# Gated message passing on a graph: four VectorE operands of the edge pass move from SBUF to PSUM

**Profiler page.** The page is one execution under the profiler, slowest core; times in us unless marked ns, Lnnn a source line. Parts: engine busy times, 40 slices in busy tenths (PEclk is TensorE's granted clock), DMA queues, the critical chain, the costliest instruction groups (busy, mean ns, idle before and its releaser), DMA issues. The chain is left out here.

```text
span 3690.5 us, 55780 instructions
## 1 busy us (share of the span) xinstructions
PE 2613.4 (71%) x16586; PEld 2242.2 (61%) x16587; DVE 2119.9 (57%) x4946; ACT 892.8 (24%) x1215; POOL 1853.5 (50%) x1687
## 2 busy tenths in 40 slices
PE   3999999996999955655665665555655655655655
PEld 2777777775777755555555555555555555555553
DVE  8999999984221164544544544544544544544557
ACT  2555555551000021111111111111111111111111
POOL 4000000002000037777777777777777777777774
PEclk6999999997999977777777777777777777777777
DMA  2333333335777623333333333333333333333320
GB/s 76 156 141 139 150 146 139 145 152 190 254 255 259 227 69 84 85 82 83 85 82 83 85 82 83 85 82 83 85 82 83 85 83 83 84 83 84 83 75 27
DMA packets 171124, 416.86 MB, mean 113 GB/s; under 512 B 67711, under 2 KB 127424, under 8 KB 153674
## 3 DMA queue, kind: packets, MB, share of 16 engines
q1 hardware_dynamic: 93706, 257.76, 18.9%
q0 software_dynamic: 77376, 158.57, 16.7%
HBM read 299.78 MB, written 116.41 MB: 113 GB/s over the span
## 5 line engine op out<-in xcount | busy, mean ns | idle before, releaser
L531 POOL DMA_INDIRECT room<-hidden_table,idx x1612 | 1736.6, 1077 | 504.6 <-issue 504.6
L772 PE MATMUL psum<-w_edge_sb,ea_sb 128*128 128x192 f32 x3232 | 1013.4, 501 | 884.4 <-DVE room L1353 882.8
L772 PEld LDWEIGHTS psum<-w_edge_sb,ea_sb 128*128 128x128 f32 x3232 | 940.3, 314 | 912.6 <-DVE room L1353 895.8
L1353 DVE TENSOR_TENSOR room<-room,psum 128x768 f32<-128x768 f32 x404 | 367.4, 951 | 1045.0 <-DMA room<-hidden_table,idx 1045.0
L615 PE MATMUL psum<-x,room 128*128 128x291 bf16 (+1 forms) x6664 | 922.3, 287 | 12.3 <-DVE x L1165 12.3
L615 PEld LDWEIGHTS psum<-x,room 128*128 128x128 f16 x6664 | 648.6, 97 | 202.2 <-DVE x L1165 12.6
L882 ACT ACTIVATE room<-room 128x768 f32<-128x768 f32 x404 | 340.7, 844 | 1613.0 <-DVE room L1353 1608.9
L853 ACT CAST room<-psum 128x784 f16<-128x784 f32 x544 | 435.0, 813 | 344.7 <-PE psum L608 344.7
L1081 DVE TENSOR_SCALAR okey<-iota_key,key_now 128x392 f16<-128x392 f16 (+2 forms) x1632 | 435.7, 334 | 0.5 <-PE psum L608 0.5
L608 PE MATMUL psum<-okey,ol 128*128 128x392 f16 (+2 forms) x2720 | 400.5, 281 | 40.6 <-DVE okey L1081 40.6
L505 POOL TENSOR_TENSOR x_nm<-x_nm,t 128x672 f32<-128x672 f32 x4 | 8.1, 2016 | 788.5 <-DVE t L1159 788.5
(11 more groups left out here) (154 smaller groups left out, 974.0 us busy)
## 6 DMA issues: line engine op xcount, KB each, us to landing
counts<-room SPq DMA_DIRECT2D x68, 1568.0 KB, 5.2
room<-counts SPq DMA_DIRECT2D x68, 1568.0 KB, 6.5
ea_sb<-in_ea SPq DMA_DIRECT2D x202, 128.0 KB, 2.3
room<-hidden_table,idx POOLq DMA_INDIRECT x1612, 2.8
hidden_table<-room SPq DMA_DIRECT2D x7, 672.0 KB, 3.5
idx<-in_src SPq DMA_DIRECT2D x202, 4.0 KB, 1.6
out_nodes<-room SPq DMA_DIRECT2D x7, 336.0 KB, 2.7
room<-in_dst SPq DMA_DIRECT2D x1, 808.0 KB, 5.0
```

Of the source, the lines that this page charges most:

```text
L531: pool.indirect_dma_start(hid[:, k, t, 0:D2], None, hidden_table, bass.IndirectOffsetOnAxis(ap=idx[:, k, t:t + 1].bitcast(U32), axis=0),). ...
L772: mm = nc.tensor.matmul(pre_ps[h][:, t, :], ea_sb[:, k, h * P:h * P + P], w_edge_sb[:, t, :], start=True, stop=True)
L1353: nc.vector.tensor_tensor(part, part, pre_ps[h], ALU.add).then_inc(pre_added, 1)
```

**Starting point.**

| | before |
|---|---|
| median of 3 runs, us | 3693.45 (3692.48 to 3693.96) |
| profiled execution: time, us | 3692.39 |
| profiled execution: span, us | 3690.5 |
| TensorE matmul busy | 2613.4 us (71%) |
| VectorE busy | 2119.9 us (57%) |
| GpSimd busy | 1853.5 us (50%) |
| ScalarE busy | 892.8 us (24%) |
| mean granted TensorE clock | 0.813 of full speed |

**Reference program.**

```python
edge_input = jnp.concatenate([x[src], edge_attr], axis=-1)
messages = _gelu(edge_input @ mW1 + mb1) @ mW2 + mb2
gates = jax.nn.sigmoid(_gelu(edge_input @ gW1 + gb1) @ gW2 + gb2)
aggregated = jax.ops.segment_sum(messages * gates, dst, num_segments=x.shape[0])
combined = jnp.concatenate([x, aggregated], axis=-1)
update = _gelu(combined @ uW1 + ub1) @ uW2 + ub2
h = x + update
...
return (h - mu) * jax.lax.rsqrt(var + 1e-05) * ln_g + ln_b
```

**Patch.** The column numbers `iota` and the gate weights `w_gate2` are copied once into PSUM bank 5, ahead of the third pass. The gate product is written to PSUM (banks 6 and 7) in place of SBUF and reduced from there; the 0/1 matrix is written to PSUM bank 6, over the product, and read from there by `weigh`. Because the two share a bank, VectorE waits for the reduce before it builds the matrix, and, but for the first group, for the weighting of the group before ahead of the gate product. The weighted matrix `hot` stays in SBUF, since TensorE reads it.

```diff
--- before.py
+++ after.py
@@ -168,9 +168,7 @@
         out_nm = within(0, NT * D).rearrange("p (t f) -> p t f", f=D)
         at3 = RING * GT * HW
         hot = within(at3, GT * W).rearrange("p (t w) -> p t w", t=GT)
-        hot01 = within(at3 + GT * W, GT * W).rearrange("p (t w) -> p t w", t=GT)
-        prod = within(at3 + 2 * GT * W, GT * D).rearrange("p (t f) -> p t f", t=GT)
-        at4 = at3 + 2 * GT * W + GT * D
+        at4 = at3 + GT * W
         xT = within(at4, NP)[0:D, :]
         at5 = at4 + NP
         hid_nm = within(at5, C * D2).rearrange("p (c f) -> p c f", c=C)
@@ -215,6 +213,12 @@
         pre_ps = [psum[:, 1 + 2 * h:3 + 2 * h, :].rearrange("p b (t n) -> p (b t) n", t=2)[:, :, 0:D2]
                   for h in range(2)]
         slots = psum[:, :, :].rearrange("p b (s n) -> p (b s) n", n=P)
+
+
+        iota_ps = psum[:, 5, 0:W]
+        w_gate2_ps = psum[:, 5, W:W + D]
+        prod_ps = slots[:, 24:24 + GT, 0:D]
+        hot01_ps = psum[:, 6, 0:GT * W].rearrange("p (t w) -> p t w", t=GT)
         turned = slots[:, 0:C, :]
         turned_x = slots[:, 8:8 + C, :]
         hid_ps = psum[:, 4:8, :].rearrange("p b (t n) -> p (b t) n", t=2)[:, 0:C, 0:D2]
@@ -246,6 +250,7 @@
         s_cleared = sem("s_cleared")
         s_inv = sem("s_inv")
         s_shift = sem("s_shift")
+        s_in_psum = sem("s_in_psum")
         s_bias_rows = sem("s_bias_rows")
 
         class Split:
@@ -1289,7 +1294,11 @@
             for register in (more, wides):
                 dve.reg_mov(register, 0)
 
-            over_tiles = iota[:, 0:W].unsqueeze(1).to_broadcast([P, GT, W])
+            dve.wait_ge(node2.copied, NC)
+            nc.vector.tensor_copy(iota_ps, iota[:, 0:W]).then_inc(s_in_psum, 1)
+            nc.vector.tensor_copy(w_gate2_ps, w_gate2_sb[:, :]).then_inc(s_in_psum, 1)
+            dve.wait_ge(s_in_psum, 2)
+            over_tiles = iota_ps.unsqueeze(1).to_broadcast([P, GT, W])
 
             def over_window(a):
                 return a.unsqueeze(2).to_broadcast([P, GT, W])
@@ -1297,7 +1306,7 @@
             def match(ps, g):
 
 
-                nc.vector.tensor_tensor(hot01[:, :, :], over_tiles,
+                nc.vector.tensor_tensor(hot01_ps, over_tiles,
                                         over_window(local[:, bass.ds(g, 1), :].rearrange("p g t -> p (g t)")),
                                         ALU.is_equal).then_inc(ps.matched, 1)
 
@@ -1355,11 +1364,14 @@
             def gate_products(g, k):
 
                 dve.wait_ge(hidden_done, 2 * g + 2)
-                nc.vector.tensor_tensor(prod[:, :, :], hid[:, k, :, 0:D],
-                                        w_gate2_sb[:, :].unsqueeze(1).to_broadcast([P, GT, D]), ALU.mult)\
+                if not is_first(g):
+                    dve.wait_ge(pass3.hot_set, g)
+                nc.vector.tensor_tensor(prod_ps, hid[:, k, :, 0:D],
+                                        w_gate2_ps.unsqueeze(1).to_broadcast([P, GT, D]), ALU.mult)\
                     .then_inc(gate_prod, 1)
                 dve.wait_ge(gate_prod, g + 1)
-                nc.vector.tensor_reduce(gate_dot[:, :], prod[:, :, :], AX_X, ALU.add).then_inc(gate_dotted, 1)
+                nc.vector.tensor_reduce(gate_dot[:, :], prod_ps, AX_X, ALU.add).then_inc(gate_dotted, 1)
+                dve.wait_ge(gate_dotted, g + 1)
                 match(pass3, g)
 
             def weigh(g):
@@ -1368,7 +1380,7 @@
                 nc.vector.tensor_scalar(gate[:, :], gate_tanh[:, :], 0.5, 0.5, ALU.mult, ALU.add).then_inc(gate_set, 1)
                 dve.wait_ge(pass3.matched, g + 1)
                 dve.wait_ge(gate_set, g + 1)
-                nc.vector.tensor_tensor(hot[:, :, :], hot01[:, :, :], over_window(gate[:, :]), ALU.mult)\
+                nc.vector.tensor_tensor(hot[:, :, :], hot01_ps, over_window(gate[:, :]), ALU.mult)\
                     .then_inc(pass3.hot_set, 1)
 
             add_node_part(0, 0, 0)
```

**After the run.**

| | before | after |
|---|---|---|
| median, us | 3693.7 (4 runs) | 3484.73 (3484.12 to 3485.17, 4 runs) |
| span of the profiled execution, us | 3690.5 | 3482.9 |
| VectorE busy, us | 2119.9 | 2121.3 |
| TensorE matmul busy, us | 2613.4 | 2608.6 |
| GpSimd busy, us | 1853.5 | 1642.5 |

A forecast was written before the change was run, and what follows sets the result against it. The prediction took GpSimd issuing gathers to bound the third pass: (1.077 - 0.95) x 1612 = 205 us go, and 3693.5 - 205 = 3488.5 us. It predicted 3488 us, range 3473 to 3535.

The forecast's parts named there:

- The limit and the sum: Third pass: GpSimd's gather issue is the limit; all gathers fall to 0.95 us, saving 205 us, a group taking 10.0 us.
- VectorE's slack: Third pass: VectorE works 5.43 us per group; added waits and PSUM-write costs, a few tenths, fall into its idle time.
- The operands as the cause: Third pass: three of eight gathers take 1.28 to 1.41 us beside operations whose operands all lie in SBUF.
- the gate product, and the reduce after it: Third pass: first of three places said to lengthen a gather, the others being the match and the weighting.
- strongest rival: Third pass: any long VectorE operation starting just before gathers delays them; nothing gained, 3696 us; within 0.2% had chance 0.05.
- The price of one delay: Third pass: one of three delays staying was said to lose a third of the gain, 68 us.
- partial case: Third pass: an operand or output left in SBUF still disturbs GpSimd, one delay stays, 68 us lost, 3557 us.

**Why the prediction was right, and where its steps were not.**

**The cause of the gain.** In the third pass GpSimd issues 1612 gathers back to back and sets the time of each group. Before the change three gathers of eight took 1.11 to 1.43 us instead of 0.95, and each of them started inside a VectorE operation with two inputs in SBUF. After it all but the very first take 0.96 us or less: GpSimd's busy time in them fell from 1736.6 to 1525.2 us, by 211 us, and the kernel by 209 us, from 3693.7 to 3484.73 us. With only the gate weights of the product read from SBUF again, and all else as changed, the kernel took 3545.86 us, 60.5 us more than a run on the same chip in which the product kept them in PSUM (there the match's constant was back in SBUF, and delayed nothing), and one gather of eight was long again. For each of the three operations the gathers at one and the same place can be compared: 0.4 to 0.6 us into the product they took 1.22 to 1.35 us before the change and 0.95 us after it; 0.22 us into the match 1.28 us before it and 0.95 us with nothing but the column numbers in PSUM; about 0.20 us into the weighting 1.31 us before it and 0.95 us in the changed kernel with the product's weights back in SBUF.

**The limit and the sum: right.** The prediction took GpSimd's issuing of gathers as what bounds the pass, all of the mean excess of 1.077 over 0.95 us as removable, and so 205 us for 1612 gathers and a group of 10.0 us. Measured were 209 us and 9.98 us per group.

**VectorE's slack: right.** It forecast that added waits and writes to PSUM would vanish in idle time. VectorE's wait for gathered rows went from 1045.0 to 662.5 us in all and stayed well above zero; writing the product to PSUM moved it from 952 to 955 ns. GpSimd never waited for a free row of the buffer that it gathers into: all its idle time between gathers is still issue time (504.6 us before, 505.3 us after). The waits and the moved outputs brought nothing either: with the outputs in SBUF, no added wait and only the two constants in PSUM the kernel took 3481.64 us, against 3485.34 us on the same chip for the changed kernel with one constant back.

**The operands as the cause: right, but the reduce was wrongly counted in.** The prediction named "the gate product, and the reduce after it". With only the two constants moved the reduce still read SBUF, and in 199 groups a gather started inside it and took 0.95 us. In the trace before, too, the gather that overlapped product and reduce ended 0.81 us after the product's end, while the reduce was running. One SBUF input is harmless here; two are not. The forecast's strongest rival, that any long VectorE operation delays gathers whatever its operands, falls with the gathers that start at the same place in the same operation and are long or not by where one input lies. The prediction also spoke of large operands, and size is not what counts: the match's two inputs are 64 column numbers and eight targets in each partition, both read over and over for its 512 elements, and it stopped 199 gathers.

The gather beside the match took 1.28 us while both inputs lay in SBUF, and 0.95 us at the same offset of 0.22 us with one of them in PSUM. The Trainium skill's page "SBUF — State Buffer", section "Who interferes with whom", says that a VectorE instruction with two SBUF inputs contends with a GpSimd instruction that reads SBUF, and one with at most one SBUF input, outside the two-port modes, with none; the trace agrees in both halves. The same section infers that a two-input `tensor_tensor` does not stall the generation of DMA descriptors. The gathers here, whose indices lie in SBUF, were stalled beside just that, 1.11 to 1.43 us against 0.95, and the measurement decides. That the stopped step is the read of those indices fits, but no run here shows it.

**The price of one delay: wrong.** The prediction's partial case said that if one of three delays stayed, a third of the gain, 68 us, would be lost and the time be 3557 us, as if each operation carried its own price. The thirds themselves were there: before the change the delays beside product, match and weighting add up to 68, 67 and 75 us. But they don't go one by one. A gather is stopped only when it starts inside such an operation; it then ends 0.80 to 0.84 us after the operation's end, and so shifts all later ones. So the weighting, left with both inputs in SBUF, cost next to nothing, three long gathers of 1612, when the two constants were in PSUM (3481.64 us, with 3686.19 for the kernel before on that chip). Moving the gate weights alone, with match and weighting as they were, gave 210.1 us, the entire gain (3483.59 us against 3693.66). Moving the column numbers alone took away two delays and gave 142.9 us. Putting the product's weights back in the changed kernel cost 60.5 us and not 68, as the gather then starts 0.52 us into the product and waits only 0.30 us. The three thirds were a chain: the product's delay pushed the next gather into the match, and that one's the third into the weighting.

**What to carry to other kernels.**

Where GpSimd issues gathers back to back and sets the pace, look in the timeline at the VectorE operations inside which its long gathers start, and count their inputs in SBUF, small repeated ones too; one small constant read from PSUM can free the queue at almost no cost to VectorE (955 ns for the product, against 952). Price such a collision by where the starts fall, not by the count of operations: remove the first of a chain and measure before moving more. Such a gain holds as long as the phase holds: the version with one operand moved reached the same time, but its match and weighting still delay a gather that starts inside them. Four of its 1612 gathers did, and took 1.45 to 1.47 us.

**What the runs showed of the hardware that was not expected.**

- A delayed gather ended 0.80 to 0.84 us after the end of the VectorE operation, for all three operations and in each of the six kernels that had any, whether it had started 0.40 or 0.60 us before that end. The 0.13 us by which this is less than a free gather's 0.95 us fits work that the gather had done before it was stopped, but no run shows it.
- The edge is sharp. Some 500 gathers started 0.01 to 0.13 us before an operation with two SBUF inputs, in the kernels with both operands back in SBUF or only one in PSUM, and none was delayed; one that started 0.02 us after its beginning was not either; five that started 0.04 or 0.05 us after it all were (1.45 to 1.47 us). Six gathers that started in the last 0.1 us of such an operation lost nothing either. A gather already under way was not stopped and hardly slowed the large operation: with both operands back the match took 0.70 to 0.72 us beside one, against 0.70 us with none beside it.
- A small operation can wait for a gather, too, but only late in it. The small `tensor_scalar` that sets the gate, SBUF to SBUF, took 0.27 us from 2520.64 us before the change and ended at 2520.91, with the gather's end at 2520.92; with the product's weights put back it took 0.22 us in the group shown there and again ended with the gather:

```profile
2507.09 0.95 POOL L536 DMA_INDIRECT room<-hidden_table,idx  x1 [0.30 <-issue]
...
2507.81 0.22 DVE L1380 TENSOR_SCALAR gate<-gate_tanh 128x8 f32<-128x8 f32 x1
```

  After the change, where the gather before it had ended in the group shown, it took 0.17 us. Before the change 196 of the 202 took 0.25 to 0.30 us and ended with a gather. With both constants in PSUM and nothing else changed, 191 of them started within the first 0.2 us of a gather and took 0.17 to 0.20 us. This moved nothing in the kernel's time, as VectorE had idle time. The large operations showed no such stretch: the product took 952 ns before the change, beside a delayed gather, and 955 ns after.
